# An attention and feed-forward block on one core: the normed second input split into fp16 parts before it is turned, and turned by DMA instead of TensorE

## The chip, the cores and the metric

The kernel runs on one core of one Trainium2 chip. The metric is the device time of one execution in microseconds. Engines go by the names of the profile: PE is TensorE (PEld its weight loads), ACT is ScalarE, DVE is VectorE, POOL is GpSimd, and SP is the engine that issues nearly all DMAs. An instruction queue is worked off in order on each engine; engines wait for each other through semaphores.

## The reference

A transformer block on 8 sequences of 512 tokens with 128 features, 16 heads of 8, and a gated feed-forward layer of 384. All is fp32; the weights of the feed-forward layer are integers times 1/127.

```
x = x + attn(layernorm(x))          # q, k, v: projections with bias, each head layernormed with scale and bias
                                    # softmax(q k^T / sqrt(8)) v per head, then Wo and bo
x = x + ffn(layernorm(x))           # h = silu(x @ wg.T) * (x @ wu.T);  h @ wd.T
```

In the kernel the sum after the attention is called `x2`, its layernorm `x2n` (tokens on the partitions), and the turned form that the feed-forward products need, with features on the partitions, `x2T`.

## The kernel before

**Turns and units.** The work goes in 8 turns, one per sequence, and each turn in 16 units. A unit u of turn i is one group of 4 heads by one block of 128 keys: TensorE makes 4 score products (`scores`, L940), ScalarE takes exp of 3 of them in one instruction and of the fourth in a second one (`probs`, L805), and TensorE multiplies the exps of the unit before into `oacc` (`times_v`, L955). The scores of a unit overwrite the PSUM space of the unit before, so they wait until the first exp of that unit is done.

**What rides along.** Three sequences are in work at once. While turn i does the attention of sequence i, its units also carry pieces of other sequences: `e_q` and `e_k` (projections of sequence i + 2), `a_v`, `a_rq`, `a_rk` (v, and the turned q and k, of i + 1), and the pieces of i - 1: `b_Wo` (output projection), `b_x2T` (4 transposes of `x2n`), `b_g0` to `b_g2` and `b_u0` to `b_u2` (gate and up products) and `b_d` (down product). The table `SIDE` (L86) says which pieces, or which steps of a piece (`b_Wo/012` are tiles 0 to 2), stand in which unit, in a list ahead of `times_v` and one behind it. `FIRST_SIDE` (L106) is the same for turn 0. Turn 6 has no `e` pieces, turn 7 has only `b` pieces. All pieces share the two PSUM banks of `side`; `BANK` says which, and a piece waits until the occupant before it has been read.

**From x2 to the gates.** On VectorE the order of a turn is written out by hand in `turn` (L1408). The steps of sequence i - 1 there are: `take_sums`, `divide` and `turn_heads` (the attention result, `onT`), `ln2_stats` (x2 and its statistics, after `b_Wo`), then GpSimd makes the reciprocal root `rs2` (`norm_power`, L616), then `ln2_apply` (`x2n`). TensorE turns `x2n` into PSUM (`b_x2T`, unit 7), and `copy_x2T` (L1337) reads that twice: a rounded fp16 copy, times `X2_UNIT`, and an fp16 remainder. These two parts, `x2T_parts`, meet the two fp16 parts of the weights in three products per gate or up piece: high by high, low weight by high, high weight by low input (`PRODUCTS`, L77). Each product is 4 matmuls, one per strip of 32 output rows, so a whole gate or up piece has 12 matmuls.

**SP's queue.** In each turn SP issues, in this order: the second half of the score operands of sequence i, `xT` and `x` of later sequences, the stores of the q and k parts of i + 1 (`store_parts`, after VectorE's `first_part` and `second_part`), the first half of the score operands of i + 1 (`load_stack`), the residual input, and the output of i - 1.

**The end.** After turn 7 the feed-forward of the last sequence is done without overlap, by fp32 products from an fp32 `x2T` that TensorE turns and ScalarE copies (L816).

## Time and profile before

| | us |
|---|---|
| median of 3 runs | 319.85 (319.84 to 320.78) |
| the profiled execution | 320.89 |
| its span, first to last instruction | 319.1 |
| PE busy / ACT busy / DVE busy | 292.8 / 269.0 / 237.4 |
| granted TensorE clock over the span | 0.995 |

The profiled execution has 1.8 us around its span, and is 1.04 us longer than the median. Busy shares are means over the whole span; the eight turns fill it from 24.29 us (first scores) to about 300 us. Turn 5, which the rows below take as the pattern of the loop, begins with the scores at 197.30 and ends with those at 231.27. The lines are those of the kernel before; an fp32 matmul is recorded as two instructions, so `x48` of an fp32 form are 24 matmuls.

### The profile page before, as it was taken

Reading aid. Unit: us, or ns where it says so; the run is one execution under the profiler, and the core shown is the slowest. Engines: PE = TensorE matmul, PEld = TensorE weight load, DVE = VectorE, ACT = ScalarE, POOL = GpSimd, SP = SyncE. Lnnn points to the kernel's source line nnn. Section 1 sums busy time; section 2 is a strip of 40 time slices with the busy share of each in tenths; the row PEclk is TensorE's granted clock in tenths of the full one; section 3 lists DMA queues with packets and bytes.
Section 4 is the critical chain, followed back from the end, with each engine's and each line's share of the span. In section 5 each row is a group of like instructions: output and inputs, shape, how many; then the busy total and the mean of one; then the engine's idle time right before and its main releaser. Section 6 shows DMA issues by size and latency. Waiting matters only on the chain. (4 is left out here: it accounts for less than half of the span.)

```text
span 319.1 us, 10318 instructions
## 1 busy us (share of the span) xinstructions
PE 292.8 (92%) x4002; PEld 130.2 (41%) x4002; DVE 237.4 (74%) x631; ACT 269.0 (84%) x300; POOL 50.6 (16%) x93
## 2 busy tenths in 40 slices
PE   7877968899999999999999999999998998899996
PEld 7863311243343434443343325432442332233676
DVE  4998999169967897869966996699676764354355
ACT  4528877999989999899989998999999998999511
POOL 7610110041004200140005100410031100300020
PEclk9999998999999999999999999999999999999999
DMA  7434150213305240406022411322031403000000
GB/s 211 132 99 144 64 168 1 70 69 101 101 4 168 66 136 3 153 20 185 4 99 66 136 61 34 98 99 99 2 102 66 134 2 135 2 0 2 35 3 33
DMA packets 21716, 24.76 MB, mean 78 GB/s; under 512 B 2096, under 2 KB 17712, under 8 KB 21680
## 3 DMA queue, kind: packets, MB, share of 16 engines
q1 hardware_dynamic: 21104, 23.59, 22.7%
q10 hardware_dynamic: 576, 0.69, 0.6%
q8 instruction: 23, 0.38, 0.5%
q14 instruction: 13, 0.11, 0.1%
HBM read 15.36 MB, written 8.65 MB: 75 GB/s over the span
## 5 line engine op out<-in xcount | busy, mean ns | idle before, releaser
L805 ACT ACTIVATE probs<-scores 128x1536 f32<-128x1536 f32 (+1 forms) x256 | 248.7, 1026 | 22.3 <-PE scores L940 19.1
L955 PE MATMUL oacc<-probs,vaug 128*32 128x512 f32 x1024 | 135.6, 602 | 4.2 <-DVE sums_t L1302 1.9
L940 PE MATMUL scores<-qst,kst 32*128 32x512 f16 x512 | 50.7, 386 | 11.7 <-ACT probs L805 9.5
L940 PEld LDWEIGHTS scores<-qst,kst 32*128 32x128 f16 x512 | 13.0, 91 | 93.8 <-ACT probs L805 86.6
L623 POOL TENSOR_SCALAR ve<-mv 128x4 f32<-128x4 f32 (+1 forms) x17 | 4.3, 252 | 216.8 <-DVE v_c L1136 132.4
L878 PE MATMUL side<-x2T_parts,gu_parts 128*32 128x512 f16 x504 | 36.0, 381 | 0.0
L955 PEld LDWEIGHTS oacc<-probs,vaug 128*32 128x32 f32 x1024 | 26.6, 109 | 22.1 <-ACT probs L805 15.2
L878 PE MATMUL side<-wqkv,xT 128*32 128x128 f32 x736 | 29.9, 278 | 1.4 <-issue 0.9
L878 PEld LDWEIGHTS side<-wqkv,xT 128*32 128x32 f32 x736 | 18.3, 109 | 13.7 <-issue 12.6
L878 PE MATMUL side<-wdT,hT 128*32 128x128 f32 x672 | 23.8, 275 | 0.0
L878 PEld LDWEIGHTS side<-wdT,hT 128*32 128x32 f32 x672 | 18.1, 110 | 11.6 <-issue 9.5
L878 PEld LDWEIGHTS side<-x2T_parts,gu_parts 128*32 128x32 f16 x504 | 11.9, 96 | 23.6 <-issue 11.7
L1302 DVE STREAM_TRANSPOSE sums_t<-oacc 128x512 f32<-128x512 f32 (+1 forms) x17 | 11.6, 682 | 12.9 <-PE oacc L955 12.7
L1361 DVE TENSOR_TENSOR y<-side,x 128x512 f32<-128x512 f32 x7 | 4.8, 692 | 20.1 <-PE side L878 20.1
L1330 DVE TENSOR_TENSOR x<-side,x_bo 128x512 f32<-128x512 f32 x7 | 4.8, 692 | 19.2 <-PE side L878 19.2
L832 PE MATMUL scores<-ident 128*128 128x128 f32 x126 | 17.3, 295 | 1.8 <-POOL ident L602 1.8
L625 POOL TENSOR_TENSOR rs<-ve,neg_half 128x4 f32<-128x4 f32 (+1 forms) x17 | 18.4, 1083 | 1.4
L1355 DVE TENSOR_TENSOR hT<-side,ga 128x512 f32<-128x512 f32 x23 | 15.8, 688 | 3.6 <-PE side L878 3.2
L1136 DVE SCALAR_TENSOR_TENSOR qk_c<-side,rs,wqkv 128x128 f32<-128x128 f32 x64 | 17.7, 343 | 0.7 <-issue 0.6
L832 PEld LDWEIGHTS scores<-ident 128*128 128x128 f32 x126 | 16.1, 207 | 3.0 <-POOL ident L602 1.8
L1348 DVE SCALAR_TENSOR_TENSOR ga<-th,side 128x512 f32<-128x512 f32 x21 | 14.4, 688 | 3.8 <-ACT th L771 3.2
L1120 DVE TENSOR_SCALAR x2n<-x,mv,rs 128x128 f32<-128x128 f32 x32 | 10.0, 373 | 3.9 <-POOL rs L625 3.4
(161 smaller groups left out, 296.2 us busy)
## 6 DMA issues: line engine op xcount, KB each, us to landing
parts_dram<-parts SPq DMA_DIRECT2D x16, 256.0 KB, 2.5
qst<-parts_dram SPq DMA_DIRECT2D x15, 256.0 KB, 2.7
kst<-parts_dram SPq DMA_DIRECT2D x15, 256.0 KB, 3.0
x_res<-in_x SPq DMA_DIRECT2D x8, 256.0 KB, 3.4
parts_dram<-parts SPq DMA_DIRECT2D x16, 128.0 KB, 1.9
x_in<-in_x SPq DMA_DIRECT2D x7, 256.0 KB, 3.0
xT<-in_xT SPq DMA_DIRECT2D x7, 256.0 KB, 2.6
out_dram<-y SPq DMA_DIRECT2D x7, 256.0 KB, 2.1
```

What stands on the lines that cost most here:

```text
L625: pool.tensor_tensor(out=rs[:, ts], in0=ve[:, ts], in1=neg_half[:, ts], op=ALU.pow).then_inc(rs_done, 1)
L805: act.activation(out, src, ACT.Exp).then_inc(exp_done, 1)
L832: pe.matmul(out, ident[:, :], ident[:, :], start=True, stop=True)
L878: last = pe.matmul(out[cols, :], weights[:, cols], moving, start=start, stop=stop)
L940: last = pe.matmul(scores[:, j if j < TRIPLE else TRIPLE + u % 2, :], kst[r, g, kt * P:(kt + 1) * P], qst[r, g, :], start=True, stop=True)
L955: last = pe.matmul(oacc[STRIP * j:STRIP * (j + 1), :], vaug[:, kt, NG * g + j, :], probs[:, kt, j, :], start=first, stop=last_of_half)
L1120: dve.tensor_scalar(dst[:, t, :], src[:, t, :], mv[:, t, 0:1], rs[:, t:t + 1], ALU.subtract, ALU.mult).then_inc(done, 1)
L1136: last = dve.scalar_tensor_tensor(out=out[:, t, :], in0=bank[:, t * D:(t + 1) * D], scalar=rs1[:, t:t + 1], in1=wqkv[:, bias, :], op0=ALU. ...
L1302: dve.transpose(sums_t[:, blocks, :], oacc[:, cols].rearrange("p (b q) -> p b q", q=STRIP))\
L1330: dve.tensor_tensor(out=x2[:, :, :], in0=side[:, BANK["b_Wo"], :].rearrange("p (t d) -> p t d", t=NT), in1=x_bo[:, :, :], op=ALU.add).then ...
L1348: dve.scalar_tensor_tensor(out=ga[:, j, :], in0=th[:, j, :], scalar=1.0, in1=gate, op0=ALU.add, op1=ALU.mult)\
L1355: dve.tensor_tensor(out=hT[:, j, :], in0=up, in1=ga[:, j, :], op=ALU.mult)\
```

## The change

The transposes of `x2n` on TensorE (piece `b_x2T`) and the two copies out of PSUM (`copy_x2T`) go, in turns 1 to 7. In their place VectorE makes the two fp16 parts from `x2n` in SBUF, tokens on the partitions (`high_x2`, `low_x2`), and SP issues two transposing DMAs of 128 x 512 fp16 (`turn_x2`) from `x2_parts` to `x2T_parts`. The factor `X2_UNIT` moves into GpSimd's variance step, so that `x2n` already carries it. The gate and up pieces wait for the high part before their first product and for the low part before their third. The end after turn 7 keeps TensorE's transposes.

```
-        3: (["b_Wo/012"], []),
-        4: (["e_q/0", "b_Wo/3", "e_q/1"], []),
...
+        3: (["b_Wo/012", "e_q/0", "b_Wo/3", "e_q/1"], []),
+        4: ([], ["e_q/2"]),
...
+            def turn_x2(b):
+
+                for part, done in enumerate((x2_high, x2_low)):
+                    wait_apart(sp, done, b + 1, passed)
+                    if part == 0 and not (isinstance(b, int) and b == 0):
+                        wait_apart(sp, u_filled, NF * b, passed)
+                    sp.dma_start_transpose(x2T_parts[:, part, :].rearrange("p (t q) -> p t q", q=P), x2_parts[:, part, :])\
+                      .then_inc(x2T_loaded[part], 16)
...
                 if phase != "last":
                     store_parts(i + 1)
+                if phase != "first":
+                    turn_x2(i - 1)
+                if phase != "last":
                     load_stack(i + 1, 0, stackA_loaded)
...
+                    pool.tensor_scalar(ve[:, ts], mv[:, ts, 1], LN_EPS, X2_UNIT ** -2, ALU.add, ALU.mult)\
+                        .then_inc(ve_done, 1)
...
-                        pe.wait_ge(x2T_done, b + 1)
+                        pe.wait_ge(x2T_loaded[0], 16 * (b + 1))
...
+                        if xp == 1:
+                            pe.wait_ge(x2T_loaded[1], 16 * (b + 1))
...
-                dve.tensor_scalar(x2T_parts[:, 0, :], bank, X2_UNIT, None, ALU.mult).then_inc(x2T_high, 1)
-                dve.wait_ge(x2T_high, b + 1)
-                dve.scalar_tensor_tensor(out=x2T_parts[:, 1, :], in0=bank, scalar=X2_UNIT, in1=x2T_parts[:, 0, :],
-                                         op0=ALU.mult, op1=ALU.subtract).then_inc(x2T_done, 1)
+            def high_x2(b):
+                dve.wait_ge(x2n_done, NT * (b + 1))
+                at_least(dve, x2T_loaded[0], 16 * b)
+                dve.tensor_copy(x2_parts[:, 0, :], x2n[:, :, :].rearrange("p t d -> p (t d)")).then_inc(x2_high, 1)
+
+            def low_x2(b):
+                dve.wait_ge(x2_high, b + 1)
+                at_least(dve, x2T_loaded[1], 16 * b)
+                dve.tensor_tensor(out=x2_parts[:, 1, :], in0=x2n[:, :, :].rearrange("p t d -> p (t d)"),
+                                  in1=x2_parts[:, 0, :], op=ALU.subtract).then_inc(x2_low, 1)
```

The pieces are laid over the units anew. TensorE's queue in units 3 and 4 of turn 1 before (L940 scores, L878 pieces, L955 `times_v`):

```order
L940 MATMUL scores<-qst,kst 128x512 x4
L878 MATMUL side<-wo,onT 32x128 x12
L955 MATMUL oacc<-probs,vaug 32x512 x4
L940 MATMUL scores<-qst,kst 128x512 x4
L878 MATMUL side<-wqkv,xT 32x128 x4
L878 MATMUL side<-wo,onT 32x128 x4
L878 MATMUL side<-wqkv,xT 32x128 x4
L955 MATMUL oacc<-probs,vaug 32x512 x4
```

The same two units now (L957 scores, L896 pieces, L972 `times_v`):

```order
L957 MATMUL scores<-qst,kst 128x512 x4
L896 MATMUL side<-wo,onT 32x128 x12
L896 MATMUL side<-wqkv,xT 32x128 x4
L896 MATMUL side<-wo,onT 32x128 x4
L896 MATMUL side<-wqkv,xT 32x128 x4
L972 MATMUL oacc<-probs,vaug 32x512 x4
L957 MATMUL scores<-qst,kst 128x512 x4
L972 MATMUL oacc<-probs,vaug 32x512 x4
L896 MATMUL side<-wqkv,xT 32x128 x4
```

The last tile of `b_Wo` and two steps of `e_q` moved from unit 4 into unit 3, which has 24 piece matmuls now instead of 12; unit 4 has 4. TensorE's queue in units 7 and 8 before:

```order
L940 MATMUL scores<-qst,kst 128x512 x4
L871 MATMUL side<-ident,x2n 128x128 x4
L878 MATMUL side<-wqkv,xT 32x128 x4
L955 MATMUL oacc<-probs,vaug 32x512 x4
L940 MATMUL scores<-qst,kst 128x512 x4
L955 MATMUL oacc<-probs,vaug 32x512 x4
L878 MATMUL side<-x2T_parts,gu_parts 32x512 x12
```

And now:

```order
L957 MATMUL scores<-qst,kst 128x512 x4
L972 MATMUL oacc<-probs,vaug 32x512 x4
L957 MATMUL scores<-qst,kst 128x512 x4
L896 MATMUL side<-x2T_parts,gu_parts 32x512 x4
L972 MATMUL oacc<-probs,vaug 32x512 x4
L896 MATMUL side<-x2T_parts,gu_parts 32x512 x16
```

Unit 7 is left without a piece, and unit 8 begins the gates one `times_v` earlier, with 20 matmuls instead of 12. Further on, `b_u1` and `b_u2` stand whole ahead of `times_v` in units 11 and 12, and `b_d/012` is split in unit 13 into two steps ahead of `times_v` and one behind it, where all three stood behind it. Unit 15 keeps its 24 matmuls of `b_d`. VectorE's queue between the k affine step and the second centring before:

```order
L1251 TENSOR_SCALAR qk_f<-side,k_aff 128x512
L1330 TENSOR_TENSOR x2<-side,x_bo 128x512
L1111 BN_STATS stats2<-x2 128x6 x4
L1114 BN_AGGR mv2<-stats2 128x2 x4
L1136 SCALAR_TENSOR_TENSOR qk_c<-side,rs1,wqkv 128x128 x4
L1275 CAST parts<-qk_f 128x1024
L1120 TENSOR_SCALAR x2n<-x2,mv2,rs2 128x128 x4
L1279 TENSOR_TENSOR parts<-qk_f,parts 128x1024
L1340 TENSOR_SCALAR x2T_parts<-side 128x512
L1342 SCALAR_TENSOR_TENSOR x2T_parts<-side,x2T_parts 128x512
```

And now:

```order
L1268 TENSOR_SCALAR qk_f<-side,k_aff 128x512
L1292 CAST parts<-qk_f 128x1024
L1347 TENSOR_TENSOR x2<-side,x_bo 128x512
L1128 BN_STATS stats2<-x2 128x6 x4
L1131 BN_AGGR mv2<-stats2 128x2 x4
L1296 TENSOR_TENSOR parts<-qk_f,parts 128x1024
L1137 TENSOR_SCALAR x2n<-x2,mv2,rs2 128x128 x4
L1357 CAST x2_parts<-x2n 128x512
L1362 TENSOR_TENSOR x2_parts<-x2n,x2_parts 128x512
L1153 SCALAR_TENSOR_TENSOR qk_c<-side,rs1,wqkv 128x128 x4
```

The q and k parts are made around x2's statistics, and the two x2 parts follow `x2n` at once. On SP's queue the two transposing DMAs stand behind the four stores of those parts and ahead of the two loads of the score operands. At the end of a turn VectorE now does `fill_v(i + 1, 0)` and `divide(i, 0)` ahead of `result`, and at its beginning `fill_v(i, 1)` ahead of `take_sums(i - 1, 1)`. In turn 0 the projections of sequence 2 are spread over units 6 and 7 instead of standing behind unit 6, and `a_v`, `a_rq` and `a_rk` moved by up to one unit.

## Rows read from the trace of the kernel before

**Rows 1.** The page, part 1: busy us of each engine, share of the span
```profile
PE 292.8 (92%) x4002; PEld 130.2 (41%) x4002; DVE 237.4 (74%) x631; ACT 269.0 (84%) x300; POOL 50.6 (16%) x93
```

**Rows 2.** Chain of waits, turn 6: start us, us, what
```profile
240.24 1.46 ACT probs L805
...
242.24 1.46 ACT probs L805
```

**Rows 3.** Timeline of TensorE, turn 5, units 0, 3 and 4: start us, us, operation
```profile
197.30 0.40 PE L940 MATMUL scores<-qst,kst 32*128 32x512 f16 x4
...
203.56 0.39 PE L940 MATMUL scores<-qst,kst 32*128 32x512 f16 x4
203.89 0.86 PE L878 MATMUL side<-wo,onT 128*32 128x128 f32 x24
...
205.54 0.40 PE L940 MATMUL scores<-qst,kst 32*128 32x512 f16 x4
...
206.11 0.40 PE L878 MATMUL side<-wo,onT 128*32 128x128 f32 x8
```

**Rows 4.** Timeline of TensorE, turn 5, unit 7 and the next scores
```profile
211.44 0.39 PE L940 MATMUL scores<-qst,kst 32*128 32x512 f16 x4
211.77 0.66 PE L871 MATMUL side<-ident,x2n 128*128 128x128 f32 x4
212.35 0.43 PE L878 MATMUL side<-wqkv,xT 128*32 128x128 f32 x8
...
213.57 0.39 PE L940 MATMUL scores<-qst,kst 32*128 32x512 f16 x4
```

**Rows 5.** Timeline of TensorE, turn 5, the gates of unit 9
```profile
215.87 0.83 PE L878 MATMUL side<-x2T_parts,gu_parts 128*32 128x512 f16 x12
216.52 1.03 PE L955 MATMUL oacc<-probs,vaug 128*32 128x512 f32 x8
```

**Rows 6.** Timeline of ScalarE, turn 5, the first tanh
```profile
215.84 0.61 ACT L771 ACTIVATE th<-side 128x512 f32<-128x512 f32 x1
216.31 1.96 ACT L805 ACTIVATE probs<-scores 128x1536 f32<-128x1536 f32 x2
```

**Rows 7.** Timeline of TensorE, turn 5, units 13 to 15, next turn
```profile
224.52 0.40 PE L940 MATMUL scores<-qst,kst 32*128 32x512 f16 x4
...
226.66 0.39 PE L940 MATMUL scores<-qst,kst 32*128 32x512 f16 x4
...
228.64 0.40 PE L940 MATMUL scores<-qst,kst 32*128 32x512 f16 x4
228.96 1.52 PE L878 MATMUL side<-wdT,hT 128*32 128x128 f32 x48
230.30 1.04 PE L955 MATMUL oacc<-probs,vaug 128*32 128x512 f32 x8
231.27 0.40 PE L940 MATMUL scores<-qst,kst 32*128 32x512 f16 x4
```

**Rows 8.** Timeline of VectorE, turn 5, from x2 to the split parts
```profile
206.58 0.69 DVE L1330 TENSOR_TENSOR x<-side,x_bo 128x512 f32<-128x512 f32 x1 [2.49 <-PE side L878]
...
208.09 0.51 DVE L1114 BATCH_NORM_AGGREGATE mv<-stats 128x2 f32<-128x6 f32 x4
...
210.40 1.12 DVE L1120 TENSOR_SCALAR x2n<-x,mv,rs 128x128 f32<-128x128 f32 x4
...
212.56 0.69 DVE L1340 TENSOR_SCALAR x2T_parts<-side 128x512 f16<-128x512 f32 x1
```

**Rows 9.** Groups by line and shape: busy us, mean ns
```profile
L1259 DVE CAST parts<-qk_f 128x512 f16<-128x512 f32 x1 | 0.4, 426 | 0.0
```

**Rows 10.** DMA issues, part 6's view in full: KB each, median us from issue to landing
```profile
parts_dram<-parts SPq DMA_DIRECT2D x16, 128.0 KB, 1.9
...
wd_i<-in_w_downT SPq DMA_DIRECT2D x1, 192.0 KB, 5.5
```

**Rows 11.** Timeline of TensorE, turn 0, unit 9
```profile
47.12 1.64 PE L955 MATMUL oacc<-probs,vaug 128*32 128x512 f32 x8 [1.90 <-DVE sums_t L1302]
```

More of the change, by code:

```diff
@@ L88 @@
         2: (["a_rk"], []),
-        3: (["b_Wo/012"], []),
-        4: (["e_q/0", "b_Wo/3", "e_q/1"], []),
-        5: (["e_q/23"], []),
-        6: (["e_k/01"], ["e_k/2"]),
-        7: (["b_x2T", "e_k/3"], []),
-        8: ([], ["b_g0"]),
-        9: (["b_u0"], ["b_g1"]),
-        10: (["b_g2"], []),
-        11: (["b_u1/01"], ["b_u1/2"]),
-        12: ([], ["b_u2"]),
-        13: ([], ["b_d/012"]),
+        3: (["b_Wo/012", "e_q/0", "b_Wo/3", "e_q/1"], []),
+        4: ([], ["e_q/2"]),
+        5: (["e_q/3"], ["e_k/0"]),
+        6: (["e_k/123"], []),
+        8: (["b_g0/0"], ["b_g0/12", "b_u0/01"]),
+        9: (["b_u0/2"], ["b_g1"]),
+        10: ([], ["b_g2"]),
+        11: (["b_u1"], []),
+        12: (["b_u2"], []),
+        13: (["b_d/01"], ["b_d/2"]),
         14: (["b_d/34"], ["b_d/5"]),
         15: (["b_d/6789AB"], [])}
-BANK = {"a_v": 0, "a_rq": 1, "a_rk": 0, "b_Wo": 1, "e_q": 0, "e_k": 1, "b_x2T": 0, "b_g0": 0, "b_u0": 1,
+BANK = {"a_v": 0, "a_rq": 1, "a_rk": 0, "b_Wo": 1, "e_q": 0, "e_k": 1, "b_g0": 0, "b_u0": 1,
         "b_g1": 0, "b_g2": 1, "b_u1": 0, "b_u2": 0, "b_d": 0}
-FIRST_SIDE = {1: (["a_v/0"], []),
-        3: (["a_v/12"], []),
-        4: ([], ["a_v/3"]),
-        5: ([], ["a_rq"]),
-        6: (["a_rk"], ["e_k/012", "e_q/0", "e_k/3", "e_q/123"])}
+FIRST_SIDE = {2: (["a_v/0"], ["a_v/1"]),
+        3: ([], ["a_v/2"]),
+        4: (["a_v/3"], []),
+        5: (["a_rq"], []),
+        6: ([], ["a_rk", "e_q/01"]),
+        7: (["e_q/2", "e_k/0", "e_q/3", "e_k/123"], [])}
 BANK.update({"f_q": BANK["e_q"], "f_k": BANK["e_k"]})
@@ L622, in norm_power @@
                     wait_apart(pool, vc_done, b, passed)
-                pool.tensor_scalar(ve[:, ts], mv[:, ts, 1], LN_EPS, None, ALU.add).then_inc(ve_done, 1)
+                if rs is rs1:
+                    pool.tensor_scalar(ve[:, ts], mv[:, ts, 1], LN_EPS, None, ALU.add).then_inc(ve_done, 1)
+                else:
+                    pool.tensor_scalar(ve[:, ts], mv[:, ts, 1], LN_EPS, X2_UNIT ** -2, ALU.add, ALU.mult)\
+                        .then_inc(ve_done, 1)
                 pool.wait_ge(ve_done, b + 1 + n)
@@ L816, in _ @@
             for half, cols in enumerate(half_cols):
-                act.wait_ge(x2T_filled, B + half)
-                act.activation(x2T[:, cols], x2Ts[half][:, 0:S // 2], ACT.Copy, scale=X2_UNIT).then_inc(last_x2T_done, 1)
+                act.wait_ge(x2T_filled, half + 1)
+                act.activation(x2T[:, cols], x2Ts[half][:, 0:S // 2], ACT.Copy).then_inc(last_x2T_done, 1)
             for j in range(NF):
@@ L906, in piece @@
                         last.then_inc(Wo_filled, 1)
-                elif what == "x2T":
-                    pe.wait_ge(x2n_done, NT * (b + 1))
-                    transposes(bank, lambda t: x2n[:, t, :]).then_inc(x2T_filled, 1)
                 elif what[0] in "gu":
@@ L1457, in turn @@
                     affined(i + 1, 1)
+                    first_part(i + 1)
                 if behind:
                     ln2_stats(i - 1)
+                if ahead:
+                    second_part(i + 1)
+                if behind:
+                    ln2_apply(i - 1)
+                    high_x2(i - 1)
+                    low_x2(i - 1)
                 if early:
@@ L1462, in turn @@
                 if ahead:
-                    first_part(i + 1)
-                if behind:
-                    ln2_apply(i - 1)
-                if ahead:
-                    second_part(i + 1)
-                if behind:
-                    copy_x2T(i - 1)
+                    sums_v(i + 1)
                 if early:
                     centred(i + 2, 1)
+                    later_square(i + 2, 0)
                 take_sums(i, 0)
-                if ahead:
-                    sums_v(i + 1)
                 if behind:
                     silu(i - 1, 0, side[:, BANK["b_g0"], :])
+                    times_up(i - 1, 0, side[:, BANK["b_u0"], :])
                 if early:
                     later_square(i + 2, 1)
-                if behind:
-                    times_up(i - 1, 0, side[:, BANK["b_u0"], :])
-                if early:
-                    later_square(i + 2, 0)
+                    sums_qk(i + 2)
                 if behind:
                     silu(i - 1, 1, side[:, BANK["b_g1"], :])
-                if early:
-                    sums_qk(i + 2)
                 if ahead:
@@ L1494, in turn @@
                     silu(i - 1, 2, side[:, BANK["b_g2"], :])
-                divide(i, 0)
-                if behind:
                     times_up(i - 1, 2, side[:, BANK["b_u2"], :])
@@ L1501, in turn @@
                     heads_normed(i + 2)
+                if ahead:
+                    fill_v(i + 1, 0)
+                divide(i, 0)
                 if behind:
                     result(i - 1)
-                if ahead:
-                    fill_v(i + 1, 0)
             turn(0, "first")
```

13 lines of the change are left out of this document (6 added, 7 removed).

## The prediction, made before the changed kernel ran

> **What bounds the kernel now.** I read first the busy shares, then the chain that ended last, then one turn of the loop unit by unit. The shares [rows 1] point at TensorE: 92% against 84% for ScalarE. They are means, and both engines wait for each other, so the place to look is the pace of the units. The chain [rows 2] shows it where nothing disturbs: one exp of three heads begins 2.00 us after the one before (240.24, 242.24), of which the exp takes 1.46 and the rest is the wait for the scores that overwrite its input, the scores themselves and the hand over. So a unit cannot be shorter than some 2.00 us, however little else TensorE has to do in it. Turn 5 lasts 33.97 us (197.30 to 231.27) [rows 3, 7]. Sixteen units of 2.00 and three tanh, which come between two exps and push the next by 0.47 each (215.84 to 216.31) [rows 6], are 33.4.
>
> The second thing to see is that TensorE's work in a unit costs nothing up to that pace and costs in full beyond it. Unit 3 has scores, 12 piece matmuls and `times_v`, and the next scores start 1.98 us later (203.56 to 205.54) [rows 3]. Unit 15 has 24 piece matmuls: scores 0.32, pieces 1.34, `times_v` 0.97, together 2.63 to the next scores [rows 7]. And the lateness of 0.65 is not made up later: a light unit waits for its exp and takes 2.00 again. TensorE's total is therefore not the measure; what counts is how far single units stand above 2.00. Above it in turn 5 are unit 15 (2.63), unit 13 (2.14) [rows 7] and unit 7 (2.13) [rows 4]; the others, those with a tanh apart, lie within about 0.15.
>
> **The change part by part.**
>
> *The transposes go.* In unit 7 they occupy 211.77 to 212.35, 0.58 us [rows 4]; the unit keeps no piece at all and falls from 2.13 to 2.00. That is -0.13, not -0.58: the rest of the saved time becomes waiting for the exp.
>
> *The new places of the pieces.* Unit 3 now has 16 matmuls of `b_Wo` and 8 of `e_q`, all ahead of `times_v`. They are 128-column fp32 strips like the 24 of unit 15, so I take that unit's row whole: 2.63 instead of 1.98, +0.65. Units 4 to 6 have 4, 8 and 12 such matmuls and stay at the pace; being idle instead of just in time costs them at most 0.03 each, +0.05. Unit 8 has 20 gate matmuls. Twelve take 0.65 (215.87 to 216.52) [rows 5], so 20 take 1.08; with scores 0.33 and `times_v` 0.97 that is 2.38. In this unit the first tanh follows the exps, so the pace allows 1.96 to 2.00 plus 0.47, about 2.45: hidden, with under 0.1 to spare, and I put +0.05 for the hand overs. Unit 13 loses a third of what stood behind its `times_v`, and has 0.33 + 0.66 + 0.97 = 1.96 with no wait that I can see: from 2.14 to 2.00, -0.14. Units 14 and 15 keep what they have, so the 0.65 at the end of a turn stays. Sum for a turn with all pieces: +0.65 + 0.05 + 0.05 - 0.13 - 0.14 = +0.48 us.
>
> *VectorE.* Two reads of PSUM of 0.69 us [rows 8] (the second copy is alike) become a cast of 0.43 [rows 9] and a subtraction that I take at the same 0.69: -0.26 us, worth nothing, as VectorE waits 2.49 us for TensorE in this very stretch [rows 8]. Its work is bounded from both sides by that: none of it sets the end unless the chain to the gates does.
>
> *The chain to the gates,* in turn 5's times. `b_Wo`'s last tile started at 206.11 and x2 at 206.58, 0.47 later [rows 3, 8]. It now starts after 12 + 4 matmuls: 203.89 + 0.88 = 204.77, so x2 at 205.24. From x2 to the last statistics are 1.51 us, from there to `x2n` 2.31 (GpSimd's root lies in it), and `x2n` takes about 1.05 [rows 8]: it is done at 210.1, the high part at 210.5, the low part at 211.1. The second half of the q and k parts' split now lies beside GpSimd's root, where the second centring lay. Unit 8's scores come at 203.56 + 2.63 + 4 x 2.00 = 214.2, and `b_g0` wants the high part at 214.5, the low part (third product, behind `times_v`) at 215.9. So a transposing DMA has 4.0 us from its release, the second one 4.7.
>
> *The transposing DMA* does not occur in the trace. Below it is bounded by the plain DMA of the same 128 KB, 1.9 us from issue to landing, above by the slowest landing of any, 5.5 us [rows 10], which was one of several queued together at the start, as these two are queued behind four stores. I take 3 us, nearer to the first, since the same bytes move and SP is free by then: in time, cost 0. At 5.5 the gates of each turn are 1.5 us late, on the path in full. SP's queue past which it is put: the loads of the next score operands stand behind it, but they wait for the scores of unit 7 anyway and are wanted a half turn later, so they hide it. TensorE's new waits at `b_g0` hold back `times_v` and the next scores, so any lateness reaches ScalarE at once.
>
> Two statements of the Trainium skill pull apart here. "Advanced Engine Details and Errata", section X-Bar Transpose (TRN2), says that transposing DMAs are as fast as ordinary ones; by it the DMA is in time and the sum stands. "VectorE: DVE Perf Modes", section The three transpose paths, gives 1.3 us for one 128 x 128 block by DMA against 0.39 by TensorE; four blocks in a row would be an estimated 5.2 us, 1.2 late, +8 us in seven turns. No row here shows either.
>
> *Turn 0.* TensorE's pieces are spread better, but unit 9 there waits 1.90 us for VectorE's `sums_t` [rows 11], and VectorE's own order in that turn is unchanged and without gaps: 0, bounds -0.7 and +0.3. *Turns 6 and 7* have no `e_q`, so unit 3 has 16 matmuls: 0.33 + 0.88 + 0.97 = 2.18, +0.2; against it the -0.13 and -0.14 above: 0.
>
> **Sum.** Five turns (1 to 5) at +0.48 are +2.4 us on the profiled execution's 320.89: 323.3. That execution is 1.04 above the median of the runs, so the forecast for the median is 319.85 + 2.4 = 322.2 us.
>
> **The rivals.**
>
> *The transposes come late.* At the upper bound of 5.5 us, 1.5 us in each of seven turns are +10.5, with the +2.4 some 332.8; a landing at 4.5 gives 326. It decides from 4.0 us on. For it: a form that no row shows, two of them in one queue, behind stores. Against it: 128 KB land in 1.9.
>
> *TensorE's total is the bound after all.* Then the lateness of unit 3 is made up in units 4, 5 and 7, which became lighter, and a turn shrinks by the removed 0.58: 7 x 0.58 = 4.1, so 315.8 us. For it: 92% busy. It decides if the scores of those units follow each other in under 1.95 us; against it, unit 15's lateness is not made up in the units behind it, and exps stand 2.00 apart where TensorE idles.
>
> *The gains pay for unit 3.* If the short wait in the first units goes too (the units within 0.15 above the pace), and unit 8 costs nothing, a turn is at about +0.1 to +0.2 and the two short ones are at -0.3: about 320.2 us. For it: VectorE's order at a turn's start is new. Against it: those steps wait for the same `times_v` as before.
>
> **How the numbers follow.** Forecast, 321 to 324: 0.45. Late transposes: 0.25. TensorE's total: 0.16. Paid for: 0.14. About 0.3%, 1 us, is what a measurement of this kernel can tell from no change. Slower by more than that are the first two cases, 0.70; within it the last, 0.14; faster the third, 0.16. The range goes from 318.8, which leaves most of the third case out, to 331, beyond which lies perhaps a third of the late ones: together about 0.2. The forecast's own range is 321 to 324.
>
> **What would show it.** In the changed kernel's timeline of TensorE, unit 3 should take 2.6 us to the next scores and units 4 to 7 two each; if it takes 2.0, or those less than 1.95, the price is wrong. Units 7 and 13 should fall to 2.0. The wait of `b_g0` on the DMA should be absent, its DMAs landing by some 3 us after the high part; a wait there of 0.5 to 3 us per turn is the late case. Turn 0 should end where it did, and the end behind turn 7 should be unchanged. I am wrong if the sum of a loop turn is under 34.0 us.

## The result, and the profile after

| | before | after |
|---|---|---|
| median | 319.85 us (319.55 to 320.78, 4 runs) | 326.22 us (324.49 to 327.04, 4 runs) |
| ratio | | 1.0185, 95% interval 1.0159 to 1.0212 |
| profiled execution | 320.89 | 326.70 |
| its span | 319.1 | 323.7 |

Slower, by 6.4 us. The forecast was slower by 2.4, to 322.2. The sign held, and so did the wide range (318.8 to 331). The forecast's own range (321 to 324) did not: more than half of the loss came from a step that I had put at zero.

TensorE has 3.6 us less to do than in [rows 1] and the kernel takes 5.8 us more. The page, part 1 (busy us, share of the span, instructions):

```profile
PE 289.2 (89%) x3974; PEld 127.8 (39%) x3974; DVE 236.7 (73%) x631; ACT 269.4 (83%) x300; POOL 55.7 (17%) x93
```

GpSimd is the one engine that is clearly busy for longer, 55.7 us against 50.6, with the same number of instructions (ScalarE has 0.4 us more). That is the first hint, and I had not expected it.

Turn 5 unit by unit, from one unit's scores to the next (differences of the start times of the scores in the timeline of TensorE), in us:

| unit | 0 | 1 | 2 | 3 | 4 | 5 | 6 | 7 | 8 | 9 | 10 | 11 | 12 | 13 | 14 | 15 | turn |
|---|---|---|---|---|---|---|---|---|---|---|---|---|---|---|---|---|---|
| before | 2.13 | 1.98 | 2.15 | 1.98 | 1.98 | 1.95 | 1.97 | 2.13 | 1.97 | 2.59 | 2.12 | 1.95 | 2.32 | 2.14 | 1.98 | 2.63 | 33.97 |
| after | 2.12 | 1.98 | 2.06 | 2.63 | 1.95 | 1.94 | 1.98 | 1.94 | 3.01 | 2.16 | 2.11 | 1.95 | 2.32 | 1.97 | 1.98 | 2.64 | 34.74 |

Unit 3 [rows 3] costs what was foreseen, units 7 [rows 4] and 13 [rows 7] fall, and unit 15 stays. Unit 8, which now has the first gates [rows 5], takes 3.01, where the forecast had 2.4. The timeline of TensorE's loads and products and of SP there, turn 5 (start us, us, engine, line, operation, in brackets the idle time ahead and what ended it):

```profile
215.66 0.39 PE L957 MATMUL scores<-qst,kst 32*128 32x512 f16 x4
...
216.01 2.56 SPq L530 DMA_TRANSPOSE x2T_parts<-x_parts  x2
...
217.60 0.39 PE L957 MATMUL scores<-qst,kst 32*128 32x512 f16 x4 [0.43 <-ACT probs L823]
...
218.52 0.40 PE L896 MATMUL side<-x2T_parts,gu_parts 128*32 128x512 f16 x4 [0.52 <-DMA x2T_parts<-x_parts]
...
219.84 0.34 PEld L896 LDWEIGHTS side<-x2T_parts,gu_parts 128*32 128x32 f16 x12 [0.56 <-DMA x2T_parts<-x_parts]
...
220.61 0.40 PE L957 MATMUL scores<-qst,kst 32*128 32x512 f16 x4
```

The first gate product waits for the high part, and the third for the low part. So the transposes are late. But they are not slow. The view of line L530 (min/median/max, in ns for the issue):

```profile
L530 SPq DMA_TRANSPOSE x2T_parts<-x_parts x14: 1188/1214/1972, 76.2 to 284.2; - x14
...
DMA to landing us min/median/max: 2.4/2.4/3.7
```

2.4 us to landing lies under the 3 us that I had taken. What is late is the release. The gates could start 0.33 us behind unit 8's scores of 217.60; from the issue at 216.01 to there are 1.9 us, where I had 4.0. The queue did not hold the DMAs back: SP's issue of the four stores ahead of them ended at 213.98. The chain ahead of it, timeline of unit 3's scores, GpSimd and VectorE, turn 5:

```profile
205.72 0.23 POOL L638 TENSOR_SCALAR ve<-mv 128x4 f32<-128x4 f32 x1 [26.28 <-DVE v_c L1153]
...
207.10 1.03 POOL L647 TENSOR_TENSOR v_sq<-v_c 128x512 f32<-128x512 f32 x1
...
207.16 0.39 PE L957 MATMUL scores<-qst,kst 32*128 32x512 f16 x4
...
207.72 0.97 DVE L1292 CAST parts<-qk_f 128x1024 f16<-128x1024 f32 x1
...
208.10 1.73 POOL L654 TENSOR_TENSOR x_bo<-x_res,bo_row 128x512 f32<-128x512 f32 x1
...
209.94 0.69 DVE L1347 TENSOR_TENSOR x<-side,x_bo 128x512 f32<-128x512 f32 x1 [1.25 <-POOL x_bo L654]
...
211.88 1.19 DVE L1296 TENSOR_TENSOR parts<-qk_f,parts 128x1024 f16<-128x1024 f32 x1
...
212.16 0.97 POOL L640 TENSOR_SCALAR ve<-mv 128x4 f32<-128x4 f32 x1 [2.32 <-DVE mv L1131]
...
213.21 1.03 POOL L643 TENSOR_TENSOR rs<-ve,neg_half 128x4 f32<-128x4 f32 x1
...
214.28 1.12 DVE L1137 TENSOR_SCALAR x2n<-x,mv,rs 128x128 f32<-128x128 f32 x4 [1.21 <-POOL rs L643]
215.43 0.43 DVE L1357 CAST x_parts<-x2n 128x512 f16<-128x512 f32 x1
```

Two things are to be seen. x2 (L1347, x in [rows 8]) waits 1.25 us, no longer for TensorE as in [rows 8] but for GpSimd: `x_bo`, the residual with the bias added, stands on GpSimd behind `ve`, `rs` and `v_sq` of other sequences, and those wait for `v_c`, VectorE's centred v. With all of `b_Wo` in unit 3 the sum's one operand came earlier, and the other one did not. Then the root's first step (`ve`, L640) takes 0.97 us, while VectorE's `second_part` (L1296) runs; at L638, with nothing of that kind beside it, it takes 0.23. So the high part (L1357) is ready at 215.86, 8.70 us after unit 3's scores, where my chain had 6.94. The page's group of L640 shows it over the span, that of L638 for comparison (busy us, mean ns, idle before and releaser):

```profile
L638 POOL TENSOR_SCALAR ve<-mv 128x4 f32<-128x4 f32 x8 | 1.9, 234 | 152.6 <-DVE v_c L1153 134.7
...
L640 POOL TENSOR_SCALAR ve<-mv 128x4 f32<-128x4 f32 (+1 forms) x9 | 6.4, 716 | 55.5 <-DVE mv L1131 55.5
```

**The sum, profile against profile.** Turns 1 to 5 take 35.12, 35.27, 34.80, 34.80 and 34.74 us, before 34.15, 34.15 and three times 33.97: +4.5. Turns 0, 6 and 7 with the end: -0.04, +0.02, +0.11. The span is 4.6 longer. The rest, 1.2 of the 5.8 us, lies around the span: 3.0 us in this execution, 1.8 before. Of the +4.5, unit 8 above the 2.38 that its work needs is 0.53 + 0.69 + 0.68 + 0.68 + 0.63 = 3.2 us; the rest, 1.3, is what the new places of the pieces cost.

### The profile page after: what moved, and what is told of

Same layout as the page of the kernel before. It is cut to its first block, busy times and chain, and to the rows that moved or that the text cites. A ratio compares the mean times of both kernels' runs of the same rounds, so it can differ in the third digit from the quotient of the medians.

```text
span 323.7 us, 10308 instructions
## 1 busy us (share of the span) xinstructions
PE 289.2 (89%) x3974; PEld 127.8 (39%) x3974; DVE 236.7 (73%) x631; ACT 269.4 (83%) x300; POOL 55.7 (17%) x93
## 4 chain that ended last, share of the span: by engine, by line
PE 30%; ACT 20%; DVE 14%; issue 11%; POOL 8%; DMA 4%; POOLq 0%; ACTq 0%; DVEq 0%; SPq 0%
ACT probs L823 20%; PE oacc L972 10%; PE side L896 10%; PE scores L957 7%; DMA x2T_parts<-x_parts 4%; POOL x_bo L654 3%; DVE v_c L1153 2%; POOL rs L643 2%; DVE x2n L1137 2%; DVE qk_f L1268 2%; POOL ve L640 2%; POOL v_sq L647 2%; PE scores L1061 1%; DVE x L1347 1%; DVE stats L1128 1%
## 5 line engine op out<-in xcount | busy, mean ns | idle before, releaser
L972 PE MATMUL oacc<-probs,vaug 128*32 128x512 f32 x1024 | 135.3, 601 | 3.9 <-DVE sums_t L1319 2.3
L957 PE MATMUL scores<-qst,kst 32*128 32x512 f16 x512 | 50.9, 387 | 17.3 <-ACT probs L823 16.1
L957 PEld LDWEIGHTS scores<-qst,kst 32*128 32x128 f16 x512 | 13.0, 91 | 98.1 <-ACT probs L823 89.3
L896 PE MATMUL side<-x2T_parts,gu_parts 128*32 128x512 f16 x504 | 36.2, 382 | 2.7 <-DMA x2T_parts<-x_parts 2.7
L972 PEld LDWEIGHTS oacc<-probs,vaug 128*32 128x32 f32 x1024 | 26.9, 109 | 20.3 <-ACT probs L823 12.4
L896 PE MATMUL side<-wqkv,xT 128*32 128x128 f32 x736 | 29.9, 276 | 1.9 <-DVE qk_f L1268 1.1
L638 POOL TENSOR_SCALAR ve<-mv 128x4 f32<-128x4 f32 x8 | 1.9, 234 | 152.6 <-DVE v_c L1153 134.7
L896 PE MATMUL side<-wdT,hT 128*32 128x128 f32 x672 | 25.3, 276 | 0.0
L896 PEld LDWEIGHTS side<-wqkv,xT 128*32 128x32 f32 x736 | 19.1, 109 | 15.3 <-issue 13.6
L896 PEld LDWEIGHTS side<-x2T_parts,gu_parts 128*32 128x32 f16 x504 | 12.0, 95 | 27.5 <-issue 12.0
L896 PEld LDWEIGHTS side<-wdT,hT 128*32 128x32 f32 x672 | 17.6, 109 | 13.1 <-issue 11.5
L643 POOL TENSOR_TENSOR rs<-ve,neg_half 128x4 f32<-128x4 f32 (+1 forms) x17 | 17.1, 1007 | 1.4
L640 POOL TENSOR_SCALAR ve<-mv 128x4 f32<-128x4 f32 (+1 forms) x9 | 6.4, 716 | 55.5 <-DVE mv L1131 55.5
L1137 DVE TENSOR_SCALAR x2n<-x,mv,rs 128x128 f32<-128x128 f32 x32 | 9.0, 344 | 9.4 <-POOL rs L643 9.3
L1310 DVE TENSOR_TENSOR vaug<-v_c,hy 128x128 f32<-128x128 f32 x32 | 7.9, 288 | 10.9 <-PE oacc L972 10.7
```

Source lines behind the costliest of these rows:

```text
L640: pool.tensor_scalar(ve[:, ts], mv[:, ts, 1], LN_EPS, X2_UNIT ** -2, ALU.add, ALU.mult)\
L643: pool.tensor_tensor(out=rs[:, ts], in0=ve[:, ts], in1=neg_half[:, ts], op=ALU.pow).then_inc(rs_done, 1)
L896: last = pe.matmul(out[cols, :], weights[:, cols], moving, start=start, stop=stop)
L957: last = pe.matmul(scores[:, j if j < TRIPLE else TRIPLE + u % 2, :], kst[r, g, kt * P:(kt + 1) * P], qst[r, g, :], start=True, stop=True)
L972: last = pe.matmul(oacc[STRIP * j:STRIP * (j + 1), :], vaug[:, kt, NG * g + j, :], probs[:, kt, j, :], start=first, stop=last_of_half)
L1137: dve.tensor_scalar(dst[:, t, :], src[:, t, :], mv[:, t, 0:1], rs[:, t:t + 1], ALU.subtract, ALU.mult).then_inc(done, 1)
```

## The experiments

In each, the ratio is to the kernel before, with its 95% interval. Differences are to the changed kernel unless something else is said.

**1. The residual first on GpSimd.** The one edit moves `residual`, which makes `x_bo`, ahead of the other steps of GpSimd's turn.

```
             def turn(i, phase):
+                if "b" in PHASES[phase]:
+                    residual(i - 1)
                 if "e" in PHASES[phase]:
...
                 if "b" in PHASES[phase]:
-                    residual(i - 1)
...
```

> The changed kernel, with GpSimd's residual step (x_bo) moved ahead of its two other steps in each turn. My theory: in the changed kernel x2 waits 1.25 us for x_bo in unit 4, so the high part, its DMA and b_g0 are late, and unit 8 takes 3.06 instead of 2.45. Then x2 starts when b_Wo is done, the DMA is in time, the wait of b_g0 is gone, and each of turns 1 to 5 is 0.6 us shorter: -3 us, about 323. Rival: the wait is the DMA's own (its issue and landing behind the parts' stores), and GpSimd's order changes nothing: 326.

Measured: 322.79 us (321.11 to 323.29), ratio 1.0087 (1.0064 to 1.0110). Timeline, turn 5:

```profile
205.11 0.69 DVE L1348 TENSOR_TENSOR x<-side,x_bo 128x512 f32<-128x512 f32 x1 [0.17 <-PE side L897]
...
207.33 0.97 POOL L640 TENSOR_SCALAR ve<-mv 128x4 f32<-128x4 f32 x1 [2.94 <-DVE mv L1132]
...
213.86 0.40 PE L958 MATMUL scores<-qst,kst 32*128 32x512 f16 x4 [0.43 <-ACT probs L824]
...
216.24 0.39 PE L958 MATMUL scores<-qst,kst 32*128 32x512 f16 x4
```

x2 waits for TensorE again, and unit 8 takes 2.38 in every turn (216.24 - 213.86), although `ve` is as long as before. So the wait for `x_bo` made the gates late. Taking it away is worth 3.4 us between the medians, and 3.2 in the five turns of the profiled executions. These now stand at 34.58, 34.60, 34.12, 34.11 and 34.12, together +1.3 over the kernel before, which agrees with the 1.3 above.

**2. A light unit 3.** Only the table of pieces: all of `b_Wo` in unit 3, `e_q` from unit 4.

```
-        3: (["b_Wo/012", "e_q/0", "b_Wo/3", "e_q/1"], []),
-        4: ([], ["e_q/2"]),
+        3: (["b_Wo"], []),
+        4: (["e_q/012"], []),
```

> The changed kernel with e_q's first three steps in unit 4, so that unit 3 has b_Wo alone (16 matmuls). If the two prices add on their own (unit 3 too heavy, unit 8 waiting), unit 3 falls from 2.63 to 2.18 and the time by 0.45 x 5 = 2.2 us, to 324. My theory: x2 is released by x_bo, not by b_Wo, so unit 8 only comes 0.45 us earlier to the same late DMA; unit 3 gains 0.45, unit 8 loses 0.45, and the time stays at 326.

Measured: 325.23 us (324.12 to 326.79), ratio 1.0138 (1.0108 to 1.0168). Unit 3 fell from 2.63 to 2.20, and unit 8 rose from 3.01 to 3.38 in turn 5. Timeline, turn 5:

```profile
210.26 0.69 DVE L1347 TENSOR_TENSOR x<-side,x_bo 128x512 f32<-128x512 f32 x1 [1.24 <-POOL x_bo L654]
...
218.85 0.40 PE L896 MATMUL side<-x2T_parts,gu_parts 128*32 128x512 f16 x4 [0.91 <-DMA x2T_parts<-x_parts]
```

The gates come when the chain through GpSimd lets them, and what is gained ahead of them is waited away: the turns stay at 34.8, and the five together are 0.14 us shorter. The rest of the 1.0 us between the medians is no gain that the runs can tell: the two sets of four runs overlap over most of their width, and the profiled span is 0.3 us longer than that of the changed kernel.

**3. Both together.** Edits 1 and 2.

> The changed kernel with GpSimd's residual step first, as in the run before, and e_q's first three steps in unit 4, so that unit 3 has b_Wo alone. My theory: with x_bo early, x2 follows b_Wo, which ends earlier now, the high part lands about 0.3 us ahead of b_g0, and the lighter unit 3 (2.18 instead of 2.63) is gained in full in turns 1 to 5: -2.2 us against the residual step alone (322.8), so about 320.6. Rival: unit 8 comes 0.45 earlier to a DMA that has no slack, and gives it back: 322.8.

Measured: 320.52 us (319.09 to 322.53, 12 runs), ratio 1.0012 (0.9992 to 1.0033): equal to the kernel before. Timeline, turn 5, its first scores and those of turn 6:

```profile
196.72 0.40 PE L958 MATMUL scores<-qst,kst 32*128 32x512 f16 x4
...
230.44 0.40 PE L958 MATMUL scores<-qst,kst 32*128 32x512 f16 x4
```

Unit 3 is 2.20 and unit 8 is 2.38 in turns 1 to 5. Turns 3 to 5 take 33.78, 33.72 and 33.72, some 0.2 us each under the 33.97 of before, turns 1 and 2 together 0.26 more. Against experiment 1, the five turns are 1.7 us shorter: the edit that was worth 0.14 there while x2 was late is worth twelve times that once it is on time.

**4. The split's second half ahead of the statistics,** so that it does not run beside `ve`.

```
                     first_part(i + 1)
+                    second_part(i + 1)
                 if behind:
                     ln2_stats(i - 1)
-                if ahead:
-                    second_part(i + 1)
-                if behind:
                     ln2_apply(i - 1)
```

> The changed kernel with VectorE's second_part ahead of ln2_stats, in the time in which it waits for x_bo. My theory: GpSimd's variance step takes 0.97 instead of 0.24 us because second_part runs on VectorE beside it; moved, the step is short again, x2n comes 0.7 us earlier, the DMA is in time and turns 1 to 5 are 0.6 shorter: about 323. Rival: the step is slow for its second operation (the factor), then it stays at 0.97 and the time at 326.

Measured: 325.51 us (324.95 to 326.11), ratio 1.0153 (1.0127 to 1.0178). I had expected 323. Timeline, turn 5:

```profile
208.59 1.74 POOL L654 TENSOR_TENSOR x_bo<-x_res,bo_row 128x512 f32<-128x512 f32 x1
...
209.22 2.20 DVE L1296 TENSOR_TENSOR parts<-qk_f,parts 128x1024 f16<-128x1024 f32 x1
...
211.34 0.68 DVE L1347 TENSOR_TENSOR x<-side,x_bo 128x512 f32<-128x512 f32 x1
...
213.55 0.20 POOL L640 TENSOR_SCALAR ve<-mv 128x4 f32<-128x4 f32 x1 [3.22 <-DVE mv L1131]
```

`ve` is short again, 0.20, with the same two operations in it: its 0.97 came from what ran beside it. But `second_part` now ran beside `x_bo` and took 2.20 instead of 1.19, so x2 started later and the gain was spent. The two engines hold each other up, and a step moved out of one's way came into the way of another. The rows also show how: `x_bo` started first and took no longer than in the changed kernel (1.74 against 1.73), and `second_part` ended 1.09 us behind `x_bo`'s end (211.42 against 210.33), about as long as it takes by itself. Unit 8 takes 3.14 in turn 5, against 3.01 in the changed kernel.

**5. A plain DMA instead of the transposing one,** with the same bytes and the same place in the queue. This kernel leaves out the turning, so the gates multiply the wrong operand; only its time is of use.

```
-                    sp.dma_start_transpose(x2T_parts[:, part, :].rearrange(...), x2_parts[:, part, :])
+                    sp.dma_start(x2T_parts[:, part, :], x2_parts[:, part, :])
```

> The changed kernel with plain DMAs of the same 128 KB in place of the transposing ones, so that what the gates multiply isn't turned. It measures the price of the turning alone: issue 1.2 us against about 0.4, landing 2.4 against 1.9. If that difference is the lateness, unit 8 falls from 3.06 to about 2.45 and the time to 323; if the release of the high part is what is late whatever carries it, unit 8 stays near 3.06 minus 0.5, and the time is 324.

Measured: 322.94 us (322.39 to 324.03), ratio 1.0088 (1.0055 to 1.0120). Timeline, turn 5, and the view of the DMA issues (KB each, us to landing):

```profile
207.39 0.69 DVE L1347 TENSOR_TENSOR x<-side,x_bo 128x512 f32<-128x512 f32 x1 [1.25 <-POOL x_bo L654]
...
213.47 1.14 SPq L530 DMA_DIRECT2D x2T_parts<-x_parts  x2
```
```profile
x2T_parts<-x_parts SPq DMA_DIRECT2D x14, 128.0 KB, 2.0
```

The wait for `x_bo` is untouched, yet unit 8 is at 2.53 (217.59 - 215.06), since both parts are issued within 1.14 us instead of 2.56 and land in 2.0 instead of 2.4. So the transposing form is dearer, by 0.4 us for the first part and, with the difference of one issue ahead of it (half of 2.56 - 1.14), by an estimated 1.1 for the second. With x2 on time that is hidden (experiment 1), with x2 late it is paid.

**6. Unused transposes in the kernel before.** Two transposing DMAs per turn, of constant data into a tile that nothing reads, at the place in SP's queue where the change has its own.

> The kernel before with two transposing DMAs of 128 x 512 fp16 per turn, of constant data into a tile that nothing reads, at the place where the changed kernel has them. It measures what the transfers cost by themselves. My theory: nothing inside the span, as nobody waits for them and SP's later loads have a half turn to spare; but the time around the span, 1.8 us in all runs of before, becomes up to 3.0 in some of the runs, as in the other kernels with such DMAs: 320.6 to 321.6. Rival: they slow the stores and loads beside them, and the turns grow: 322 or more; or they do nothing at all: 320.6 with 1.8 us around each span.

Measured: 320.49 us (319.56 to 321.33, 12 runs), ratio 1.0000 (0.9986 to 1.0014); the median landing is 2.5 us. Neither turns 3 to 5 (33.97, 33.97 and 33.96) nor the time around the span (1.8 to 1.9 in all runs) moved; turns 0 to 2 together are 0.3 us shorter. The transfers cost nothing that can be seen, as traffic or as work in SP's queue; the longer time around the span that I had expected was not there.

**7. The old places of the pieces, with the residual first.** The units 3 to 9 as in the kernel before, without `b_x2T`; the units behind them as in the changed kernel.

```
-        3: (["b_Wo/012", "e_q/0", "b_Wo/3", "e_q/1"], []),
+        3: (["b_Wo/012"], []),
+        4: (["e_q/0", "b_Wo/3", "e_q/1"], []),
...
-        8: (["b_g0/0"], ["b_g0/12", "b_u0/01"]),
+        8: ([], ["b_g0"]),
```

> The changed kernel with GpSimd's residual step first and the pieces of units 3 to 9 where the kernel before has them (b_Wo/3 in unit 4, b_g0 whole behind times_v of unit 8), without b_x2T. No unit is heavy now, but x2 comes 1.3 us later against the scores. My theory: the low part, issued 1.2 us behind the high one, lands about 1 us after b_g0 wants it, so unit 8 takes 2.9 instead of 1.97; turns near 34.3 us and about 323. If the DMA has slack here, turns are 33.5 and the time 318.

Measured: 327.45 us (326.42 to 328.47), ratio 1.0208 (1.0179 to 1.0237), the wrong way from the 323 that I had expected. Timeline, turn 5:

```profile
208.00 0.39 PE L959 MATMUL scores<-qst,kst 32*128 32x512 f16 x4
...
211.02 0.69 DVE L1349 TENSOR_TENSOR x<-side,x_bo 128x512 f32<-128x512 f32 x1 [1.49 <-PE side L898]
...
217.82 0.40 PE L959 MATMUL scores<-qst,kst 32*128 32x512 f16 x4 [0.33 <-ACT probs L825]
...
220.92 0.40 PE L898 MATMUL side<-x2T_parts,gu_parts 128*32 128x512 f16 x4 [0.70 <-DMA x2T_parts<-x_parts]
...
221.26 0.39 PE L959 MATMUL scores<-qst,kst 32*128 32x512 f16 x4
```

Here TensorE makes x2 late, as it did before the change, with the last tile of `b_Wo` in unit 4: x2 starts 3.0 us after unit 3's scores (208.00), against 2.8 in the changed kernel and 1.7 in experiment 1. Unit 8 takes 3.44 (221.26 - 217.82). So `b_Wo` moved forward has a use: the path by DMA needs x2 early. The steps of `e_q` that make unit 3 heavy have none, as experiment 3 shows.

**8. Number 7 with the whole split behind the low part,** and SP's transposes ahead of its stores.

```
-                if ahead:
-                    second_part(i + 1)
                 if behind:
                     ln2_apply(i - 1)
                     high_x2(i - 1)
                     low_x2(i - 1)
+                if ahead:
+                    second_part(i + 1)
```

> As the run with the old places, with second_part behind the two x2 parts on VectorE and the transposing DMAs ahead of the parts' stores on SP, so that GpSimd's variance step has no VectorE work beside it (0.2 instead of 0.97 us) and the stores are out of the way. My theory: the high part is 0.7 us earlier, in time, the low part late by some 0.3, which the first tanh hides; turns 33.5 to 33.6 against 33.97 before: about 318, faster than the kernel before. Rival: the second transposing DMA stays late, 320 to 321.

Measured: 326.29 us (325.30 to 327.72), ratio 1.0197 (1.0171 to 1.0223), expected 318. `ve` was short (0.20), and unit 8 fell from 3.44 to 2.64, but unit 9 rose to 3.37. Timeline, turn 5:

```profile
218.44 0.40 PE L897 MATMUL side<-x2T_parts,gu_parts 128*32 128x512 f16 x4 [0.32 <-DMA x2T_parts<-x_parts]
...
220.49 1.07 PE L973 MATMUL oacc<-probs,vaug 128*32 128x512 f32 x8 [0.39 <-DVE sums_t L1320]
```

The DMA wait became short, and `times_v` of unit 9 waited for VectorE's `sums_t`, which stands behind `second_part` in VectorE's new order. It came 3.6 us after unit 8's scores, and 3.2 in number 7.

**9. The layout alone:** the kernel before, with TensorE's transposes, and the change's table of pieces and order on VectorE.

> The kernel before with the changed tables and VectorE's changed order, but x2n still turned by TensorE, in unit 7, and copied out of PSUM. It gives the price of the layout alone. My theory: unit 3 costs 0.65 per turn and the units behind gain most of it back, x2's lateness does not matter because the turning by TensorE needs less time than the DMA, and unit 8 shows no wait: about 321.3. If the layout is what made the changed kernel slow, 326.

Measured: 328.12 us (327.89 to 328.61), ratio 1.0238 (1.0211 to 1.0264), expected 321.3. Timeline, turn 5, unit 7:

```profile
217.86 0.39 PE L941 MATMUL scores<-qst,kst 32*128 32x512 f16 x4
...
218.79 0.65 PE L872 MATMUL side<-ident,x2n 128*128 128x128 f32 x4 [0.54 <-DVE qk_c L1137]
...
220.37 0.39 PE L941 MATMUL scores<-qst,kst 32*128 32x512 f16 x4
```

The transposes need a bank of `side` that the centred q is still being read from, so unit 7 takes 2.51 and unit 8 2.99. The centring stands behind `x2n` in VectorE's order, and `x2n` is late here too: x2 waits 1.24 us for `x_bo` (L637). So the lateness that experiment 1 took away lies in this run as well, and it gives no clean price for the layout; the layout with TensorE's transposes and the residual first was not run. It does show that with x2 late the DMA path is not the slower of the two (326.22 against 328.12).

**10. The gates a unit earlier.** All pieces laid out anew around the DMA path, with the residual first: `b_Wo` in unit 2, the gates from unit 7 on, and the 12 steps of `b_d` over units 12 to 15 in place of 6 of them in unit 15; VectorE's order follows, with `second_part` behind the low part, and SP's transposes stand ahead of its stores.

```
-        2: (["a_rk"], []),
-        3: (["b_Wo/012", "e_q/0", "b_Wo/3", "e_q/1"], []),
-        4: ([], ["e_q/2"]),
+        2: (["b_Wo"], []),
+        3: (["a_rk"], []),
+        4: (["e_q/012"], []),
...
-        15: (["b_d/6789AB"], [])}
...
+        15: (["b_d/9A"], ["b_d/B"])}
```

> The transposing DMAs kept, and the whole turn laid out from what the runs showed: GpSimd's residual step first, b_Wo in unit 2 (VectorE turns the heads before it centres v, and takes a later sequence's statistics at the end of the turn), second_part behind the two x2 parts, gates from unit 7 on, so that b_d is spread over units 12 to 15 and no unit but the second has more than 16 piece matmuls. My theory (single units above the pace are what costs, and x2's release is what makes the DMA late): high part lands 1.5 us ahead of b_g0, unit 15 falls from 2.63 to 2.0, turns of 33.2 us against 33.97 before and 33.7 in the light unit 3: 315 to 316.5, faster than both kernels. Rival: VectorE's new order makes another wait and the turns stay at 33.7 or more, 320.

Measured: 320.82 us (319.72 to 322.24, 12 runs), ratio 1.0014 (0.9997 to 1.0031), expected 315 to 316.5. Unit 15 fell from 2.63 to 1.98, and turns 1 and 2 to 33.44 and 33.63. But in turns 3 to 5 unit 12 takes 3.0 to 3.1. Timeline, turn 5, unit 12:

```profile
221.31 1.49 POOL L654 TENSOR_TENSOR x_bo<-x_res,bo_row 128x512 f32<-128x512 f32 x1 [13.18 <-DMA x_res<-in_x]
...
221.70 1.23 DVE L1220 TENSOR_SCALAR ha<-ht 128x192 f32<-128x192 f32 x1
...
222.84 0.68 DVE L1369 SCALAR_TENSOR_TENSOR ga<-th,side 128x512 f32<-128x512 f32 x1
...
223.62 0.69 DVE L1376 TENSOR_TENSOR hT<-side,ga 128x512 f32<-128x512 f32 x1
...
224.44 0.38 PEld L897 LDWEIGHTS side<-wdT,hT 128*32 128x32 f32 x16 [1.27 <-DVE hT L1376]
```

`b_d` waits for the third gate, the gate stands behind the fourth step of the inverse roots (L1220), and that step runs beside `x_bo` and takes 1.23 us. In turns 1, 2 and 6, where it starts ahead of `x_bo`, it takes 0.26.

**11. Number 10 with the third gate ahead of that step.**

```
+                if between is not None:
+                    silu(between, 2, side[:, BANK["b_g2"], :])
+                    times_up(between, 2, side[:, BANK["b_u2"], :])
                 dve.wait_ge(newton, 7 * run + 2)
                 dve.tensor_scalar(a, t, 0.375, -1.25, ALU.mult, ALU.add).then_inc(newton, 1)
```

> The kernel with the gates a unit earlier, and one thing more: VectorE takes the third gate (silu and product) between the second and third operation of the rows' inverse roots, and no longer behind the fourth. In the run before this one unit 12 took 3.0 to 3.1 us in turns 3 to 5, where its scores waited behind a product of the last matrix whose weight load had waited 1.27 us for the third gate (line L1376), and the gate had stood behind one operation of the roots that took 1.23 us beside GpSimd. Theory (that order alone made the wait): unit 12 falls to 1.98 to 2.3, so each of the turns 3 to 5 loses 0.7 to 1.05 us, and the whole is 317.6 to 318.8, below both kernels. Rival (VectorE is late there whatever the order, or the inverse roots, now later, hold back the first products of the next turn): unit 12 stays near 3.0 or units 14 to 0 grow by as much, and the time stays at 320.3 to 321.3.

Measured: 318.33 us (315.84 to 318.54, 6 runs), ratio 0.9902 (0.9867 to 0.9938): faster than both kernels, as expected. Turns 1 to 4 take 33.44, 33.40, 33.34 and 33.34, unit 12 is at 1.98 to 2.00 there. In turn 5 it still takes 2.82:

```profile
219.46 1.29 POOL L654 TENSOR_TENSOR x_bo<-x_res,bo_row 128x512 f32<-128x512 f32 x1 [13.08 <-DMA x_res<-in_x]
...
219.56 1.40 DVE L1218 TENSOR_TENSOR ht<-ht,hv 128x192 f32<-128x192 f32 x1
...
221.67 0.69 DVE L1379 TENSOR_TENSOR hT<-side,ga 128x512 f32<-128x512 f32 x1
...
222.50 0.64 PE L897 MATMUL side<-wdT,hT 128*32 128x128 f32 x16 [0.77 <-DVE hT L1379]
```

There `x_bo`, which starts when its load has landed, met the step before (L1218, 1.40 us instead of 0.36), and the gate was late again.

## Why the prediction was wrong

The step that failed is **the chain to the gates**: "x2 at 205.24", with the two parts ready 4.0 and 4.7 us ahead of the gates, and so "in time, cost 0".

- *x2's release.* I moved x2 by the 1.34 us by which `b_Wo` came earlier, as if TensorE alone released it. In the old trace it did [rows 8], but a row that I had not weighed, of GpSimd in the timeline before, turn 5, shows the other operand done at 205.79, only 0.79 us before x2 started:

```profile
204.51 1.28 POOL L636 TENSOR_TENSOR x_bo<-x_res,bo_row 128x512 f32<-128x512 f32 x1
...
209.11 1.25 POOL L625 TENSOR_TENSOR rs<-ve,neg_half 128x4 f32<-128x4 f32 x1
```

  Of the 1.34, at most 0.79 could be had. In the changed kernel the cast of the split lies beside `x_bo`, which takes 1.73, and x2 starts 2.78 us after unit 3's scores, where I had 1.68. With the residual first it starts at 1.69 (205.11 against scores at 203.42, experiment 1), and unit 8 is at 2.38 in all turns.
- *GpSimd's root.* I took its part of the chain at the old 2.31 us. `second_part`, which the new order puts beside it, made `ve` 0.74 us longer; `rs` behind it was 0.22 shorter than in the row above, so the chain lost 0.5 us here. I had written that it "now lies beside GpSimd's root", and did not ask what that costs. It is the smaller part: in experiment 1 `ve` is as long, and the gates are in time. Experiment 4 shows the cause of the 0.97 (0.20 with nothing beside it), but not a gain, since `second_part` then met `x_bo`.
- *Size.* The step put at 0 measured 0.53 to 0.69 us per turn, 3.2 us in five turns. Two slips in the chain's own figures bear on nothing: the second lead is 4.8 by its two times, and the row of `x2n` has 1.12, not 1.05.

**The transposing DMA** was right as a term: 2.4 us to landing, under the 3 that I had taken. What I had left out is its issue of 1.2 us on SP, by which the low part lands 1.2 us after the high one at the least. On my chain that would still have been in time: 210.5 + 1.2 + 2.4 = 214.1, an estimate, against 215.9. The 5.2 us that I had estimated for four blocks from the Trainium skill's "VectorE: DVE Perf Modes", section The three transpose paths, did not come: four blocks in one DMA landed in 2.4. No run here times a single block. The Trainium skill's "Advanced Engine Details and Errata", section X-Bar Transpose (TRN2), says that transposing DMAs are as fast as ordinary ones. That holds roughly for the landing and not for the issue: a plain DMA at the same place landed in 2.0 against 2.4 and issued in less than half the time (experiment 5).

**The rival of late transposes** had the symptom right (a wait at the gates, the low part's too, though in five turns and not in seven) and the mechanism wrong: a slow transfer, deciding from 4.0 us on. The transfer took 2.4. What decided was its release, 1.8 us later than I had it: 1.1 by x2, 0.5 by the root, the rest in small terms. That its 326 for a landing at 4.5 us is close to the measured time is luck. A quicker transfer does hide most of a late release (unit 8 at 2.53 in experiment 5), so the gates are late by the two together; but with x2 on time the transposing DMA is in time as it is (experiment 1).

**The new places of the pieces.** Unit 3 at 2.63 is exact, and the 0.65 is not made up in the lighter units behind it (1.95, 1.94, 1.98, 1.94): the rival that TensorE's total is the bound falls. Two of these units stand 0.01 under the 1.95 that I had set as its sign, but unit 5 took 1.95 before the change as well, so my 2.00 was some 0.05 too high as a floor. Unit 8 with 20 gate matmuls is 2.38 as worked out, once nothing is late; together with unit 9 it takes 4.54 against 4.56 before, so the tanh does hide them. Unit 13 fell by 0.16 (forecast 0.14), unit 7 by 0.19 (0.13), units 4 to 6 lost nothing (I had +0.05), and unit 2 gave 0.09 that I had not counted. These are turn 5's figures. So a turn in the middle (3 to 5) stands at +0.14 to +0.15 in experiment 1 where I had +0.48. In turns 1 and 2 it is at +0.43 and +0.45. The five together are +1.3, not +2.4: the mechanism of this term was right, its gains were put too small. That is the sum that the third rival had for a middle turn, +0.1 to +0.2, though not for all turns and not for turns 6 and 7, which gained nothing.

**Turns 0, 6 and 7** at 0: -0.04, +0.02, +0.11. In turn 6 GpSimd has less ahead of `x_bo`, which ended 1.0 us before x2 started there; no lateness there. I had forecast none, but for every turn, and for no reason that sets this one apart.

**Around the span.** I had put no term there. 1.2 us of the profiled execution's loss lie there. Two of the four runs have 1.8 us, so it is not in each of them. Experiment 6 did not reproduce it. Its cause stays open.

So of the profiled +5.8: 1.3 by the pieces (2.4 forecast), 3.2 by the late gates (0 forecast), 1.2 around the span (0 forecast), and 0.1 in the other turns.

## What to carry to other kernels

When an operation is brought forward, write down when each of its operands is done, not only the one that it waits for now: the second latest can become the bound, and its row is in the old trace. Before a step is put beside another engine's step, look in the trace for a place where the two kinds run together, since VectorE and GpSimd lengthened each other's steps four- and fivefold here (0.23 to 0.97, 0.26 to 1.29 us). And a cheaper unit is worth little while a later unit waits for something else: take away the latest wait first, and then measure the rest again (0.14 us before, 1.7 after).
